# Edge codes in pieces of 96 rows, the first lookup group moved one stage earlier, and a 128-row projection in a graph network on one core

**Trace summary.** The page is one execution under the profiler, slowest core; times in us unless marked ns, Lnnn a source line. Parts: engine busy times, 40 slices in busy tenths (PEclk is TensorE's granted clock), DMA queues, the critical chain, the costliest instruction groups (busy, mean ns, idle before and its releaser), DMA issues. The chain is left out here.

```text
span 2211.1 us, 31785 instructions
## 1 busy us (share of the span) xinstructions
PE 1767.0 (80%) x7816; PEld 1200.7 (54%) x7816; DVE 1602.7 (72%) x5809; ACT 1102.3 (50%) x3760; POOL 1180.9 (53%) x1242
## 2 busy tenths in 40 slices
PE   1998989996558899079777886999788999599992
PEld 1898888885543333069655553777662222155551
DVE  4766554655978998089778986999766666798882
ACT  0332323231485576045456765777577877433331
POOL 5777777773007777512277772000007777267776
PEclk9686766666698898555589987999995555575555
DMA  5664555551038787145588875555749999423440
GB/s 89 193 191 148 163 151 163 152 157 56 21 120 260 211 250 220 35 133 196 177 209 269 241 229 180 165 175 178 188 144 339 373 311 315 147 89 105 139 127 19
DMA packets 279786, 388.48 MB, mean 176 GB/s; under 512 B 95678, under 2 KB 124338, under 8 KB 279348
## 3 DMA queue, kind: packets, MB, share of 16 engines
q1 hardware_dynamic: 228668, 302.59, 42.7%
q0 software_dynamic: 37632, 67.06, 11.8%
q10 hardware_dynamic: 13304, 16.80, 2.3%
HBM read 236.61 MB, written 153.52 MB: 176 GB/s over the span
## 5 line engine op out<-in xcount | busy, mean ns | idle before, releaser
L701 POOL DMA_INDIRECT ring<-x_t,idx x280 | 268.2, 958 | 409.4 <-SPq L324 324.7
L701 POOL DMA_INDIRECT ring<-in_x_dram,idx x392 | 375.8, 959 | 139.9 <-issue 116.5
L701 POOL DMA_INDIRECT big<-hidden_e,idx x196 | 198.2, 1011 | 192.3 <-DVE idx L1649 133.1
L707 POOL DMA_INDIRECT out_dram<-outr,idx x196 | 196.8, 1004 | 106.4 <-issue 58.5
L763 ACT ACTIVATE outr<-z,rn 128x128 f32<-128x128 f32 x392 | 161.5, 482 | 171.7 <-DMA out_dram<-outr,idx 128.5
L2235 PE MATMUL bank<-DB,z 20*128 20x512 f32 x196 | 201.3, 1128 | 23.2 <-DVE outr L1623 7.4
L1186 DVE BATCH_NORM_STATS2 stats<-ring 128x6 f32<-128x128 f32 x196 | 42.8, 280 | 169.5 <-DMA ring<-in_x_dram,idx 151.8
L1122 ACT ACTIVATE msg<-bank 128x512 f32<-128x512 f32 x98 | 58.5, 597 | 191.3 <-PE bank L1054 191.3
L1080 PEld LDWEIGHTS bank<-bT,msg 128*128 128x128 f32 x784 | 135.8, 260 | 1.0 <-ACT msg L1122 0.9
L1080 PE MATMUL bank<-bT,msg 128*128 128x4 f32 x784 | 134.9, 295 | 0.7 <-ACT msg L1122 0.7
L1379 DVE TENSOR_TENSOR_SCAN G<-cont,G,bank 65x512 f32<-65x512 uint8 (+1 forms) x96 | 121.0, 1260 | 10.5 <-PE bank L1886 10.1
(11 more groups left out here) (464 smaller groups left out, 4928.7 us busy)
## 6 DMA issues: line engine op xcount, KB each, us to landing
hT<-in_x_dram SPq DMA_DIRECT2D x194, 256.0 KB
x_t<-outr SPq DMA_DIRECT2D x147, 256.0 KB
ring<-x_t SPq DMA_DIRECT2D x147, 256.0 KB, 3.2
xsrc_e<-ring SPq DMA_DIRECT2D x49, 256.0 KB, 2.6
xd_e<-ring ACTq DMA_DIRECT2D x49, 256.0 KB
ring<-xsrc_e SPq DMA_DIRECT2D x49, 256.0 KB, 4.0
x_t<-xT SPq DMA_DIRECT2D x49, 256.0 KB
ring<-xd_e SPq DMA_DIRECT2D x49, 256.0 KB, 2.6
```

What stands on the lines that cost most here:

```text
L701: nc.gpsimd.indirect_dma_start(to(c), None, table, bass.IndirectOffsetOnAxis(ap=idx[:, kind, (g + 1) * GT + c:(g + 1) * GT + c + 1].bitcas ...
L707: nc.gpsimd.indirect_dma_start(table, bass.IndirectOffsetOnAxis(ap=idx[:, kind, (g + 1) * GT + c:(g + 1) * GT + c + 1].bitcast(U32), axis= ...
```

**Starting point.**

| what | before |
|---|---|
| time, median of 3 runs | 2215.8 us (2214.3 to 2217.61) |
| the profiled execution | 2213.13 us, span 2211.1 us |
| mean granted TensorE clock | 0.719 of full speed |
| TensorE busy / weight loads | 80% / 54% |
| VectorE, ScalarE, GpSimd busy | 72%, 50%, 53% |

**Reference program.**

```python
def gat_layer(x, W, attn_l, attn_r, bias, src, dst, num_nodes):
    feat = (x @ W).reshape(num_nodes, H, D)
    el = jnp.sum(feat * attn_l[None], axis=-1)
    er = jnp.sum(feat * attn_r[None], axis=-1)
    e = jax.nn.leaky_relu(el[src] + er[dst], NEG_SLOPE)
    m = jax.ops.segment_max(e, dst, num_segments=num_nodes)
    ee = jnp.exp(e - m[dst])
    s = jax.ops.segment_sum(ee, dst, num_segments=num_nodes)
    msg = feat[src] * (ee / s[dst])[:, :, None]
    return jax.ops.segment_sum(msg, dst, num_segments=num_nodes) + bias
h = jax.nn.elu(gat_layer(x, W1, al1, ar1, b1, ...).reshape(N_NODES, -1))   # 4 heads of 16
h = gat_layer(h, W2, al2, ar2, b2, ...)                                     # "the second attention": 1 head of 128

x = _layernorm(x + L0(x))   # the two attentions above
x = _layernorm(x + L1(x))   # mean over in-edges of (x @ W.T)[src], + b
x = _layernorm(x + L2(x))   # two-matmul messages of x[dst] and edge_attr; mean, max and sum over dst
x = _layernorm(x + L3(x))   # attention with leaky relu, 1 head
```

**Modification.**

- The edge codes are loaded as 96 rows, one row, and a rest, source and destination codes first on one queue, the shifted codes on the other. The element-by-element loads of the first index columns are gone: GpSimd's first gather now waits for the transposed index columns, which are made first in the preparation and not last.
- Stage a: TensorE transposes the node rows one group ahead, with two PSUM banks and four buffers of columns; the small products go to the banks of the projection, ScalarE and not VectorE copies them out; in the last groups the projection follows the last turn directly.
- The lookup of the first group of c (codes loaded, one-hot, matmul, pick, row number) is done at the end of stage b. At the end of c GpSimd neither drains nor waits for its gathers; SyncE waits for them.
- Stage d: the projection's operands have 128 rows and not 66. The weights' rows 66 to 127 are zero and the data's rows there are one.
- Stage e: eight gather buffers instead of four.

```diff
@@ -89,7 +89,7 @@
         ones = sb("ones", [P, P])
         W1x = sb("W1x", [P, XW])
         W1r = sb("W1r", [P, HEADS + 1])
-        W2_s = sb("W2_s", [HF + 2, F])
+        W2_s = sb("W2_s", [P, F])
         W2x = sb("W2x", [HF, HF + 2])
         L1T = sb("L1T", [P, F])
         M1a = sb("M1a", [P, F])
...
@@ -421,27 +425,29 @@
             (attc[:, 0:1], col(att[0, 0:F])), (attc[:, 1:2], col(att[0, F:])),
         ]
 
-        edges = [
-            (e_src[0:FULL, :], src[0:FULL * CH].rearrange("(q c) -> q c", c=CH)),
-            (e_src[FULL:FULL + 1, 0:REST], rowof(src[FULL * CH:E])),
-            (e_dst[0:FULL, :], dst[0:FULL * CH].rearrange("(q c) -> q c", c=CH)),
-            (e_dst[FULL:FULL + 1, 0:REST], rowof(dst[FULL * CH:E])),
+        EVEN = FULL - FULL % 16
+
+        def code_loads(to, frm, shift):
+            return [
+                (to[0:EVEN, :], frm[shift:EVEN * CH + shift].rearrange("(q c) -> q c", c=CH)),
+                (to[EVEN:FULL, :], frm[EVEN * CH + shift:FULL * CH + shift].rearrange("(q c) -> q c", c=CH)),
+                (to[FULL:FULL + 1, 0:REST - shift], rowof(frm[FULL * CH + shift:E])),
+            ]
+
+        edges = code_loads(e_dst, dst, 0) + code_loads(e_src, src, 0)
+        CODES = len(edges)
+        edges += code_loads(e_next, dst, 1) + [
+            (e_prev[1:1 + EVEN, :], dst[CH - 1:FULL * CH - 1].rearrange("(q c) -> q c", c=CH)),
             (e_prev[0:1, 1:CH], rowof(dst[0:CH - 1])),
-            (e_prev[1:FULL, :], dst[CH - 1:FULL * CH - 1].rearrange("(q c) -> q c", c=CH)),
-            (e_prev[FULL:FULL + 1, 0:REST + 1], rowof(dst[FULL * CH - 1:E])),
-            (e_next[0:FULL, :], dst[1:FULL * CH + 1].rearrange("(q c) -> q c", c=CH)),
-            (e_next[FULL:FULL + 1, 0:REST - 1], rowof(dst[FULL * CH + 1:E])),
+            (e_prev[1 + EVEN:FULL + 1, 0:REST + 1], rowof(dst[FULL * CH - 1:E])),
         ]
+        assert EVEN == FULL - 1
         LOADS, ELOADS = len(loads), len(edges)
 
         def prep_loads(eng, half):
             eng.wait_ge(S("pads"), 1)
-            for to, frm in (edges[:4], edges[4:])[half]:
-                eng.dma_start(to, frm).then_inc(S("edges"), 16)
-            if half:
-                for n, frm in ((SRC, src), (DST, dst)):
-                    eng.dma_start(idx[:, n, GT:GT + RING * GT], frm[0:RING * GE].rearrange("(c p) -> p c", p=P),
-                                  allow_slow_non_contiguous=True).then_inc(S("idx0"), 16)
+            for to, frm in (edges[:CODES], edges[CODES:])[half]:
+                eng.dma_start(to, frm).then_inc(S(("idx0", "edges")[half]), 16)
             for to, frm in loads[half::2]:
                 eng.dma_start(to, frm).then_inc(S("weights"), 16)
 
...
@@ -502,13 +516,10 @@
                              start=True, stop=True).then_inc(S("prep_pe"), 1)
 
             pe.wait_ge(S("prep_dve"), PREP_DVE["tomake"])
-            for m in range(5):
-                if m % 2 == 0 and m:
+            for m in range(2, 5):
+                if m % 2 == 0:
                     pe.wait_ge(S("torow"), m)
-                for r in range(2):
-                    ins = nc.tensor.transpose(bank[m % 2][:, r * P:r * P + NQ],
-                                              rowsrc[m][0:NQ, r * P:(r + 1) * P], ident[0:NQ, 0:NQ])
-                ins.then_inc(S("rowps"), 1)
+                turn_row(m)
             pe.wait_ge(S("torow"), 5)
             pe.wait_ge(S("weights"), 16 * LOADS)
             nc.tensor.transpose(bank[0][:, 0:P], raw, ident[:])
...
@@ -559,14 +570,28 @@
             c.do(v.memset(ecov[:, :, CN - 2:CN - 1], 0.0))
             v.wait_ge(S("shapes"), 6)
 
-            v.wait_ge(S("edges"), 16 * ELOADS)
-            for n, t in ((0, e_src), (1, e_dst), (8, e_prev), (9, e_next)):
+            def row_in(m):
+                v.wait_ge(S("rowps"), m + 1)
+                to = idx[:, m, GT:GT + NT] if m < 3 else (lastR if m == 3 else invR)[:, :]
+                v.tensor_copy(to.rearrange("p (q r) -> p r q", r=2),
+                              bank[m % 2][:, 0:2 * P].rearrange("p (r q) -> p r q", r=2)[:, :, 0:NQ]) \
+                    .then_inc(S("torow"), 1)
+
+            v.wait_ge(S("idx0"), 16 * CODES)
+            for n, t in ((1, e_dst), (0, e_src)):
                 c.do(v.tensor_copy(cv[:, n, :], t[:]))
+            c.hold()
+            c.link(v.tensor_scalar(cv[:, 2, :], cv[:, 1, :], float(N - 1), None, ALU.min))
+            v.sem_inc(S("prep_dve"), 1)
             c.do(v.tensor_scalar(lo_i[:], e_src[:], P - 1, None, ALU.bitwise_and))
+            v.wait_ge(S("edges"), 16 * (ELOADS - CODES))
+            for n, t in ((8, e_prev), (9, e_next)):
+                c.do(v.tensor_copy(cv[:, n, :], t[:]))
+            row_in(0)
+            row_in(1)
             c.hold()
             v.tensor_copy(srclo, lo_i[:]).then_inc(S("srclo"), 1)
             q = slice(0, NQ)
-            v.sem_inc(S("prep_dve"), 1)
             c.do(v.tensor_tensor(first[:], cv[:, 1, :], cv[:, 8, :], ALU.not_equal))
             c.do(v.tensor_tensor(last[:], cv[:, 1, :], cv[:, 9, :], ALU.not_equal))
             v.tensor_tensor(contb[:, 0, :], cv[:, 1, :], cv[:, 8, :], ALU.is_equal).then_inc(S("cont_made"), 1)
@@ -606,17 +631,11 @@
             c.link(v.scalar_tensor_tensor(cv[q, 6, :], tail[q, :], carry[q, 0, 1:2], cv[q, 6, :], ALU.mult, ALU.add))
             c.link(v.reciprocal(cv[q, 5, :], cv[q, 6, :]))
 
-            c.do(v.tensor_scalar(cv[:, 2, :], cv[:, 1, :], float(N - 1), None, ALU.min))
             c.link(v.scalar_tensor_tensor(cv[:, 4, :], cv[:, 1, :], -float(SKIP), first[:], ALU.add, ALU.mult))
             c.link(v.tensor_scalar(cv[:, 4, :], cv[:, 4, :], float(SKIP), None, ALU.add))
             v.sem_inc(S("prep_dve"), 1)
-            for m in range(5):
-                v.wait_ge(S("rowps"), m + 1)
-                to = idx[:, m, GT:GT + NT] if m < 3 else (lastR if m == 3 else invR)[:, :]
-                q0 = RING * GT // 2 if m < 2 else 0
-                to = to.rearrange("p (q r) -> p r q", r=2)[:, :, q0:]
-                v.tensor_copy(to, bank[m % 2][:, 0:2 * P].rearrange("p (r q) -> p r q", r=2)[:, :, q0:NQ]) \
-                    .then_inc(S("torow"), 1)
+            for m in range(2, 5):
+                row_in(m)
             v.wait_ge(S("torow"), 5)
 
             v.memset(ones[:], 1.0)
...
@@ -1072,12 +1088,12 @@
                 g, h = q // 2, q % 2
                 need(pe, "n_dxT", q + 1)
                 if h == 0:
-                    need(pe, "n_dots", g - 1)
+                    need(pe, "a_feat", g - 1)
                     if g in extra:
                         extra[g]()
                 for k in range(GT):
-                    at = 4 * (GT * h + k)
-                    ins = nc.tensor.matmul(bank[4 + g % 2][:, at:at + 4], dxT[:, h, k * P:(k + 1) * P], bT[:],
+                    at = GT * PW + 4 * (GT * h + k)
+                    ins = nc.tensor.matmul(bank[6 + g % 2][:, at:at + 4], dxT[q % 4][:, k * P:(k + 1) * P], bT[:],
                                            start=True, stop=True)
                 ins.then_inc(S("n_dmm"), 1)
 
@@ -1103,23 +1119,29 @@
                     ins = nc.tensor.matmul(o[:, XW:PW], xT[:, s, 1, c * P:(c + 1) * P], W1r[:], start=True, stop=True)
                 ins.then_inc(S("a_mm"), 1)
 
-            for g in range(NG + 1):
-                if g < NG:
-                    hist_add(g)
-                    stat_turn(2 * g)
-                    turn(g)
-                    products(2 * g)
-                    stat_turn(2 * g + 1)
+            stat_turn(0)
+            stat_turn(1)
+            for g in range(NG - 1):
+                hist_add(g)
+                stat_turn(2 * g + 2)
+                stat_turn(2 * g + 3)
+                turn(g)
+                products(2 * g)
+                products(2 * g + 1)
                 if g:
                     project(g - 1)
-                if g < NG:
-                    products(2 * g + 1)
+            hist_add(NG - 1)
+            products(2 * NG - 2)
+            products(2 * NG - 1)
+            project(NG - 2)
+            turn(NG - 1)
+            project(NG - 1)
 
         def a_scalar(a):
             def stat_columns(q):
                 need(a, "n_dtr", q + 1)
-                need(a, "n_dmm", q - 1)
-                nc.scalar.activation(dxT[:, q % 2, :], bank[0][:], ACT.Copy).then_inc(S("n_dxT"), 1)
+                need(a, "n_dmm", q - 3)
+                nc.scalar.activation(dxT[q % 4], bank[5 * (q % 2)][:], ACT.Copy).then_inc(S("n_dxT"), 1)
 
             def columns(g):
                 s, j = g % 2, g % RING
@@ -1137,17 +1159,25 @@
                 nc.scalar.activation(feat[:, four(g), :], o[:, :, 0:FW], ACT.Copy)
                 nc.scalar.activation(ecov[:, four(g), 0:3], o[:, :, FW:XW], ACT.Copy)
                 nc.scalar.activation(negmean[:, four(g)], o[:, :, XW + HEADS], ACT.Copy)
```

(157 more changed lines are left out.)

60 lines of the change are left out of this document (15 added, 45 removed).

**Predicted.** The prediction took stage a as bound by gather issue, stage c by GpSimd's pace and stage d by VectorE. It summed 8 + 3 + 6 + 1 = 18 us to 2198 us, 8 times in 10 between 2188 and 2208 us.

**After the run.** Run time went down by 1.7%.

The changed kernel takes 2179.41 us (median of 3 runs, 2178.12 to 2181.13) against 2215.8 us before: ratio 0.9832, 95% interval 0.9814 to 0.9849, so 36.4 us less. The profiled executions have spans of 2177.7 and 2211.1 us, 33.4 us apart.

The account below looks back on a forecast made before the run.

Parts of the forecast that it names:

- The start: Before stage a's first gather: without the single-element index loads, codes and weights come sooner, gathers start near 14 us; 8 us.
- The end of stage a: Last projection of stage a, begun at 527.61 us behind node work: taking that node work ahead gives 3 us.
- The slow rival of the forecast: Stage a: TensorE's new order costs over 0.7 us in each of 49 groups, about 2232 us; slower kernel, chance 0.04.
- The first lookup: Start of stage c: first lookup done within stage b saves about 7 us, less 1 us for b's tail: 6 us.
- Stage d: Stage d: VectorE bounds it; more rows keep the projection's column count; 1 us taken for it.
- Stage e's eight buffers: Stage e: the eight buffers leave its gather pace, so 0.

**Why the prediction was wrong.**

The forecast of 18 us less had the right sign and half the size: 2179.4 us were measured and 2188 to 2208 us stated. The main cause of the faster kernel is the start. The 97-row loads of edge codes were slow, and in pieces of 96 rows the first gather starts at 9.6 us instead of 22.2 us. Behind that come the removed drain of GpSimd at the end of stage c (7.6 us with the wait before it), the first lookup moved ahead of the stage c barrier (6.2 us) and the full clock in stage d (5.6 us).

In the profile 33.4 us were gained, 15.4 us more than the sum. The barrier at the end of stage c, which the sum left out, makes 7.6 us of that; the start and stage d were each put 4.6 us too low, the end of stage a 4.8 us too high, and the lookup's 0.2 us and 3.2 us of small differences are the rest. So three steps failed: the barrier was put at nothing without a reason, the wait at the start was laid on the wrong load, and the added rows of stage d were taken to change nothing as long as the column count stays, where they doubled the clock.

The kernels with one edit put back, told below, were timed beside executions of the kernel before that took 2219.0 us in the median, 3 us more than beside the changed kernel; the stretches measure an edit better than their total times.

- **The start, forecast 8 us, measured 12.6 us, and for the wrong reason.** The forecast blamed the loads of single elements, by their issue of 9.28 us. Put back into the changed kernel they cost nothing (2177.5 us, first gather at 9.2 us), and they landed near 10.3 us, so even a wait for them would have held the first gather by only about 1 us (an estimate). With pieces of 96 rows ahead of it that issue took 1.24 us; it was long with a load of 97 rows ahead of it. With 97 rows restored, and no element-wise load, the first gather fell back to 22.7 us and the kernel took 2190.1 us; with 89 rows, also a prime number, it was 22.0 us, and with 90 rows 9.6 us. While the codes loaded (3 to 6 us), the DMA engines were busy to 0.17 with 97 rows and to 0.50 with 96. The step that failed was to read a long issue as the cost of its own transfer.
- **The end of stage a, forecast 3 us less, measured 1.8 us more.** The forecast took the time between the copy of the last columns and their projection as a wait. This gap did go from 3.6 us to 0.05 us, but it was filled with TensorE's own node work, which now stands ahead of the copy and takes its time there. The stretch from the last gather on took 15.5 us, and 16.1 us with the old order restored, so no gain of the order is seen; taking work of the same busy engine ahead isn't a gain. Why it took 1.8 us more isn't known: among kernels with the same new order it took 13.5 to 16.6 us. The slow rival of the forecast, that the new order would slow the whole stage, didn't happen either: the gathers took 496.2 us against 497.1 us.
- **The first lookup, forecast 6 us, measured 6.2 us.** Right, with its mechanism: with the lookup back at the start of stage c this stretch was 7.1 us longer and the kernel took 2188.5 us.
- **The end of stage c, not in the sum at all, measured 7.6 us.** The forecast didn't weigh the barrier without a drain. From the last gather to the first work after the barrier took 10.7 us before and 3.1 us after. With the drain alone put back it took 8.6 us and the kernel 2186.1 us; with only the wait for the gathers put back on GpSimd it took 3.2 us and the kernel 2180.2 us. So 5.5 us are the drain's; the other 2.1 us, with the drain behind the wait and not beside it, weren't tried apart. This is the largest missing term.
- **Stage d, forecast 1 us, measured 5.6 us.** That VectorE bounds it was right; that more rows change little was not. With 128 rows the granted clock was 0.92 to 0.97 in three kernels, with 66 rows 0.50 and 0.53 in two. At that clock the four transposes that GpSimd waits for take 0.60 us and not 1.06, which lets GpSimd's multiplication end before VectorE's begins. VectorE's then takes 0.69 us in every group; before, 21 of the 49 took 0.95 us. With 66 rows put back the stage was 5.1 us longer and the kernel took 2186.5 us.
- **Stage e's eight buffers, forecast 0.** From the first gather of e to the last of g it took 803.0 us before and after, so nothing was seen of them. They weren't tried alone.

The four forecast terms, 18 us together, measured 12.6 - 1.8 + 6.2 + 5.6 = 22.6 us in the profile; the 7.6 us of stage c's end and 3.2 us of smaller differences make up the 33.4 us between the two spans. The medians are 36.4 us apart; the 3 us between the two come from the profiled execution of the kernel before, which at 2213.13 us was 2.7 us faster than its median.

**What to carry to other kernels.**

Look at the row counts of the loads at the start of a kernel: a prime one such as 97 or 89 held the first gather here by 12 to 13 us against a split into 96 and 1 or 90 and 7. Where a change has several parts, give each a term of the sum, the small edit at a barrier too. Where a barrier follows indirect DMAs closely, let another engine wait for their landing and leave GpSimd's drain out, but only where GpSimd is the last to arrive: elsewhere it gave nothing. When one engine bounds a stage, look for instructions of one shape with two durations (0.69 and 0.95 us here): a collision with another engine hides there, and a faster third engine can end it.

**What the runs showed of the hardware that was not expected.**

- Rows of zero weights raise TensorE's granted clock. In stage d it was 0.50 with operands of 66 rows and a TensorE busy 133.2 of 139 us, and 0.95 with 128 rows, whether the added data were ones or zeros. The Trainium skill, "TensorE: Matmul & The Clock Gate", section "Part 1: The HAM clock gate", says that the gate follows how busy TensorE has been. The 66-row stage, busy 96% of the time at 0.50, isn't explained by that alone; what moved it were the added rows, with which the engine was busy 81.2 of 132 us.
- A drain of GpSimd shortly after its last indirect DMA of stage c held the barrier 5.5 us longer than the landing of the gathers did.
- An issue on a queue can carry the cost of what stands ahead of it: the same element-wise load took 9.28 us to issue with a load of 97 rows ahead of it and 1.24 us behind pieces of 96 rows. A load of 97 rows alone doesn't do it: with one ahead of them on that queue and no element-wise loads, the weight loads took 0.5 to 0.6 us each to issue. Which of the transfers in flight held the issue stays open.
- One GpSimd multiplication of 0.62 us made a VectorE one that began 0.21 us into it 0.26 us longer (0.95 against 0.69 us).
